# Moving bias loads, bias products and scatters in a two-layer mixture-of-experts kernel

### Which function is being tuned?

```python
t = xf * rsqrt(mean(xf * xf) + EPS) * norm_w
logits = t @ gate_w.T + gate_b
vals, idx = top_k(logits, 4)                      # 4 of 16 experts for each token
gates_k = softmax(vals)
h = einsum('mh,eoh->emo', t, w1) + b1[:, None, :] # b1: 16 x 512, the "up" bias
a = minimum(h[..., ::2], 7.0)
b = clip(h[..., 1::2], -7.0, 7.0)
act = a * sigmoid(1.702 * a) * (b + 1.0)
y = einsum('emi,edi->emd', act, w2) + b2[:, None, :]
return x + einsum('me,emd->md', G, y)             # G: gates_k, zero elsewhere
```

### What was edited?

Three things are moved, in both expert layers. The six pieces of the bias table are loaded behind the rows of slots 4 to 9 instead of slots 1 to 6. Thirteen slots instead of eight get their up bias by TensorE's product, so that ScalarE's copies begin at slot 13. The sixteen scatters of the last batch go out from GpSimd's slots 7 to 22 instead of 9 to 24; each is issued ahead of that slot's output scatter, and waits for row_to as before.

```diff
-        BY_PRODUCT = 8
+        BY_PRODUCT = 13
...
-            scatter_at = [9 + j for j in range(TPB * K)]
+            scatter_at = [7 + j for j in range(TPB * K)]
...
                     load_rows(n, place_of(n))
-                    if 1 <= t < 1 + GROUPS:
-                        if n == 1:
+                    if 4 <= t < 4 + GROUPS:
+                        if n == 4:
                             sp.wait_ge(ev("bias_stored"), 16)
-                        load_up_bias(t - 1)
+                        load_up_bias(t - 4)
```

### What did one profiled run look like?

The page is one execution under the profiler, slowest core; times in us unless marked ns, Lnnn a source line. Parts: engine busy times, 40 slices in busy tenths (PEclk is TensorE's granted clock), DMA queues, the critical chain, the costliest instruction groups (busy, mean ns, idle before and its releaser), DMA issues.

```text
span 863.9 us, 22245 instructions
## 1 busy us (share of the span) xinstructions
PE 660.8 (76%) x5316; PEld 383.9 (44%) x5316; DVE 645.7 (75%) x2163; ACT 489.3 (57%) x999; POOL 368.2 (43%) x517
## 2 busy tenths in 40 slices
PE   2212799899999717777888988887798989999910
PEld 2211466556666503223343344243565656666600
DVE  5899588768887664788788668846598867777757
ACT  2537377767777524257646545543367877777600
POOL 2676547855555504201201123341735864455510
PEclk9999999999999957889999999897899999999965
DMA  9966946865646263722220233452933654444168
GB/s 292 359 214 225 369 165 210 272 202 153 166 109 152 60 206 109 231 70 89 77 56 21 61 105 123 149 164 101 375 108 117 218 161 122 111 110 110 42 194 292
DMA packets 120914, 139.73 MB, mean 162 GB/s; under 512 B 46236, under 2 KB 102549, under 8 KB 120664
## 3 DMA queue, kind: packets, MB, share of 16 engines
q1 hardware_dynamic: 107064, 103.67, 39.4%
q0 software_dynamic: 13728, 34.64, 11.4%
HBM read 72.64 MB, written 63.46 MB: 158 GB/s over the span
## 4 chain that ended last, share of the span: by engine, by line
PE 47%; DVE 19%; issue 12%; DMA 7%; ACT 6%; POOL 4%; SPq 2%; POOLq 1%; DVEq 0%; ACTq 0%
PE banks L647 15%; PE banks L667 8%; PE banks L1703 3%; ACT w2s L1904 3%; PE banks L1679 3%; PE banks L1745 3%; PE banks L656 3%; PE banks L1633 2%; POOL x_rows L498 2%; PE banks L1656 2%; DVE X L1156 2%; DVE pbh L2063 2%; DMA arena<-y_rows 2%; PE banks L578 1%; POOL y_rows L526 1%
## 5 line engine op out<-in xcount | busy, mean ns | idle before, releaser
L526 POOL DMA_INDIRECT y_rows<-y,goal x158 | 164.5, 1041 | 161.4 <-DVE y L1120 60.8
L647 PE MATMUL banks<-w1s,rT 128*128 x684 | 170.5, 386 | 1.1 <-DVE w2s L896 1.1
L1904 ACT ACTIVATE w2s<-banks 128x1024 f32<-128x1024 f32 (+3 forms) x128 | 89.9, 702 | 97.0 <-PE banks L1687 95.1
L2063 DVE CUSTOM_DVE_ANT_0 pbh<-banks,maskq 128x128 bf16<-128x128 f32 (+3 forms) x256 | 113.2, 487 | 42.1 <-PE banks L1656 34.7
L667 PE MATMUL banks<-w2s,hsT 128*128 x948 | 129.8, 273 | 10.0 <-DVE hsT L1113 9.5
L1091 DVE TENSOR_SCALAR pbh<-banks 128x256 f32<-128x256 f32 x158 | 67.0, 424 | 80.4 <-ACT pbh L759 72.9
L784 ACT ACTIVATE banks<-arena 128x512 f32 x142 | 85.4, 601 | 44.0 <-DVE pbh L1091 37.2
L498 POOL DMA_INDIRECT x_rows<-row,row_to x80 | 85.8, 1073 | 42.3 <-DVE row_to L989 22.4
L667 PEld LDWEIGHTS banks<-w2s,hsT 128*128 128x128 f16 x948 | 83.8, 97 | 34.3 <-issue 22.4
L647 PEld LDWEIGHTS banks<-w1s,rT 128*128 128x128 f16 x684 | 63.6, 99 | 59.9 <-issue 6.3
L759 ACT ACTIVATE pbh<-banks 128x256 f32<-128x256 f32 x158 | 60.1, 381 | 38.0 <-PE banks L647 36.4
(11 more groups left out here) (292 smaller groups left out, 1154.1 us busy)
## 6 DMA issues: line engine op xcount, KB each, us to landing
row<-x_rows SPq DMA_DIRECT2D x81, 136.0 KB
arena<-in_w SPq DMA_DIRECT2D x16, 512.0 KB, 6.8
w1s<-y_rows SPq DMA_DIRECT2D x16, 512.0 KB, 4.9
arena<-y_rows SPq DMA_DIRECT2D x16, 512.0 KB, 8.0
arena<-b_rows SPq DMA_DIRECT2D x10, 768.0 KB, 8.0
qk_split<-w1s SPq DMA_DIRECT2D x48, 128.0 KB
arena<-qk_split SPq DMA_DIRECT2D x64, 96.0 KB, 2.3
w_lent<-w1s SPq DMA_DIRECT2D x10, 512.0 KB
```

The source lines that it names most:

```text
L526: pool.indirect_dma_start(y_rows[m], bass.IndirectOffsetOnAxis(ap=goal[:, n % NG, :], axis=0), y[:, n % NY, :], None, bounds_check=K * T - ...
L647: mm = pe.matmul(o, left[:, 2 * r + k, :], w1s[:, bass.ds(e, 1), k, w, :], start=False, stop=(k == HC - 1 and w == 1), skip_group_check=True)
L1904: act.activation(probs[j][:, 2 * pl:2 * pl + 2, :], banks[:, 2:4, 0:SEQ - j * P], ACT.Exp, scale=0.25).then_inc(s("exp"), 1)
L2063: dve.tensor_tensor_reduce(junk[:, (n * U + j) % 3, 0:W], query_bank[(n * U + j) % 3][:, 0:W], maskq[:, SEQ - W:], 1.0, -3e38, ALU.add, AL ...
```

### How long did it take before?

| what | value |
|---|---|
| time, median of 3 runs (lowest to highest) | 870.1 us (868.99 to 871.05) |
| the profiled execution: time, span | 865.67 us, 863.9 us |
| busy share of the span: TensorE, VectorE, ScalarE, GpSimd | 76%, 75%, 57%, 43% |
| first layer's slots start; slots 33 on start, after a wait | 85 us; 186 us |
| second layer: the rows of slot 33 on arrive | 707.8 us |
| DMA in the slice from 86.4 to 108.0 us, and the slice after | 369 GB/s, 165 GB/s |
| bias loads, both layers | 10 of 768 KB, 8.0 us from issue to landing (the two last pieces are smaller) |
| bias copies on ScalarE (L784) | 142, of 602 ns (median) |
| SyncE's row loads of slots 24 and 32, first layer, issued | 153.33 us, 175.88 us |
| GpSimd's goals of slots 20 and 28, which these wait for | 148.51 us, 169.73 us |

### What was expected?

The prediction took TensorE's first-layer wait for slot 4's rows, queued behind bias loads, as the bound. Bias loads 2 us, scatters 0.5 and products nothing gave -2.5 us, shaved to -2.1: 868.0 us, range 864.8 to 871.6.

### Did it help?

New time over old: 1.0035, so close to no change.

The changed kernel took 872.62 us (median of 20 runs, 869.02 to 876.93) against 869.51 us before (20 runs, 864.38 to 873.46): a ratio of 1.0035, with a 95% interval of 1.0019 to 1.0051. It is slower by about 3 us.

A forecast was written before the change was run, and what follows sets the result against it.

The forecast's parts named there:

- three terms: Moved bias loads gain 2 us, earlier scatters about 0.5 us in the second layer, five more bias products nothing.
- the way called strongest against it: GpSimd's two-slot lag delays goals that release row buffers; some 3 us reach TensorE, then 872.5 us; slower had chance 0.16.
- the last scatter would come 0 to 1.6 us earlier: At slot 7 GpSimd waits for destinations, then runs two slots behind; its last scatter comes 0 to 1.6 us earlier.
- SyncE, not GpSimd, paces the first layer's rows there: In the first layer SyncE sets the pace of the rows, so moving the scatters gains nothing there.
- TensorE run dry once in the first layer: After slot 2 TensorE waits 3.31 us for slot 4's rows, then six products take 2.76 us against 1.46.
- the half microsecond: In the second expert layer, the earlier scatters gain about 0.5 us.
- The bias loads were put at a gain of 2 us: Behind slots 4 to 9 they clear slot 4's backlog, 4.2 us at best; late rows of slots 6 to 9 leave 2.
- not half: Moving 4.1 MB between the rows of slots 5 to 10 takes 11 us, giving back half the bias-load gain.
- The products were put at nothing: Five bias products cost TensorE about 0.2 us each and free ScalarE of five 0.6 us copies; together nothing.

### Why was the prediction wrong: three terms mis-sized, and the way called strongest against it came true?

The forecast was 868.0 us, 2.1 us faster, in a range up to 871.6. The kernel took 872.62 us, 3.1 us more than before. The main cause that the runs show is the scatters: from slot 7 GpSimd waits 6.22 us for their destinations, its goals (the places of a slot's outputs, whose filling also frees a row buffer) come late, SyncE requests the rows of slot 18 about 2.4 us later, and that delay reaches the wait at slot 33. With the scatters back at slot 9 the kernel took 869.98 us, and with the goals taken seven slots ahead, scatters still from slot 7, 868.96 us, both about as fast as the kernel before. Scatters from slot 5 made it 878.79 us. But the scatters do not bring the loss alone: with only the bias loads put back behind slots 1 to 6, and the scatters still from slot 7, the kernel took 868.84 us. So, of the kernels with scatters from slot 7, the whole is slower beyond noise only where the bias loads are moved too; that the scatters have the larger share rests on the stretches of single traces.

**The scatters were put at a gain of 0.5 us; they cost about 2.6 us.** The prediction said that GpSimd would wait at slot 7 and run two slots behind, and that the last scatter would come 0 to 1.6 us earlier. That holds at its lower end: the first scatter went out at 132.01 instead of 132.84 us, the last at 172.90 instead of 172.75, in both kernels 41.69 us after the destinations were known. It then said that SyncE, not GpSimd, paces the first layer's rows there, and counted nothing. This is the step that failed. SyncE does pace them: it needs 42.5 to 44.3 us from slot 18 to slot 33 in every trace. But what starts that stretch was not asked. With scatters from slot 9 SyncE waits at slot 18 for the pad places and requests the rows 5.10 to 5.16 us after the destinations are known. From slot 7 it is held at slot 17 by the goal of slot 13 and is there after 7.33 to 7.59 us. The slack of 4.6 us that the goals of slot 20 had in the trace of before (goal at 148.51, load at 153.33 us) was slack late in the stretch; at its start, where the goal of slot 13 was filled at 127.19 us and the rows of slot 17 were requested by 127.75 us, there was less than the lag. The way named as the strongest against the forecast, GpSimd's lag reaching TensorE through the goals, with a time of 872.5 us, is what happened. That its time is met to 0.1 us is partly luck, as it counts neither the products' gain nor the bias loads' loss. The prediction also had TensorE run dry once in the first layer; the trace of before has further waits for rows, of 0.30 and 1.38 us at slots 33 and 34, and there the delay came out.

In the second layer the half microsecond was of the right size. TensorE's wait at slot 33 was 2.88 to 3.28 us in the three traces with scatters from slot 9, and 0.50 to 1.91 us in the four with them from slot 7. With thirteen products slot 8 to 33 took 70.29 and 70.32 us (GELU to GELU) with scatters from slot 9, and 69.23 to 69.67 us from slot 7; with eight products it did not show (70.25 and 71.26 us).

The size is less sure than the cause. Taking the move back gained 2.6 us by the medians and 0.44% by the ratios, making it alone cost 0.17% (interval -0.09 to 0.43%), and in the run with the bias loads back, the loss did not show (868.84 us). There SyncE was 1.2 us quicker to slot 33, and TensorE found the rows 1.68 us after it ran dry. In the changed kernel it waited 1.95 us and then ran its six products in 2.77 us, at a granted clock of 0.50, the lower of its two levels (1.2 and 2.4 GHz); with the scatters alone 3.66 us, and 2.77 us again. A wait of 2.06 us, with the scatters back at slot 9, was followed by 1.46 us, so the length of the wait alone does not say when the clock falls. Against that kernel, slot 13 to 33 of the changed kernel is 3.45 us longer: the rows of slot 33 are requested 1.9 us later after slot 13's GELU, and the lower clock takes 1.3 us.

**The bias loads were put at a gain of 2 us; they cost about 1.4 us.** The wait for slot 4 did shrink, from 3.31 to 0.92 us, and rows came late at slots 5 and 6, as forecast. But all of it was given back, not half: the three waits together take 3.31, 3.38, 3.75 and 4.13 us in the four traces with the loads behind slots 1 to 6, and 2.18, 3.89, 4.21 and 4.94 us in the four with them behind slots 4 to 9, and from slot 2 to slot 8 the first layer takes 21.4 us in the mean with the one order and 22.8 us with the other. Why nothing is gained can be read in the queue. With either order two bias pieces and a store of 512 KB lie between the rows of slot 4 and those of slot 6, only other pieces. In all eight executions the rows of slot 6 are turned at 104.66 to 105.76 us. What TensorE gains at slot 4 it waits for at slot 6. The loss on top is one of the clock. In the changed kernel the granted clock was 0.50 after this wait of 2.79 us (104.66 to 107.10 us), and from turning the rows of slot 6 to their up products it took 2.53 us; in the four traces with the old order it was 1.32 to 1.33 us, in the other three with the new order 2.53, 1.92 and 1.33 us. The Trainium skill says on the page "DMA: Bandwidth & Descriptors", section "Queues, rings and completion order", that each DMA engine takes the descriptors of a ring in their order; the trace agrees, with the rows of slot 6 landing 7.39 us after their issue. The other error was to take 3.31 us as the size of the wait: that trace had the longest one, and in the three other kernels with the old order it was 1.74 to 2.06 us at slot 4.

**The products were put at nothing; they gain 1.1 and 1.5 us up to slot 13 of the two layers, of which about 0.7 us is left at slot 33.** The five products do cost TensorE 0.2 us each. But one of the copies that go stood on the path of everything: in slot 10, ahead of ScalarE's two table loads. From slot 8 to slot 13 the first layer took 14.4 us instead of 15.54, the second 15.2 instead of 16.70, in every kernel with thirteen products and no lag there. The kernel with only this part took 866.65 us against 868.59 us before, a ratio of 0.9986 (0.9964 to 1.0008). So the gain in the whole is not clear of noise; the gain in the two stretches repeats in every such trace. It does not all last: in that kernel slot 8 to 33 took 70.92 us in the first layer, 71.68 before, but 70.29 us in the second, 70.25 before. There the rows of slot 33 were waited for 2.88 us, and the granted clock was 0.57 afterwards (707 to 711 us); before, after 3.22 us, it was 1.00 (707.8 to 710 us). The kernel with products and bias loads moved, and the scatters not, lost the 1.5 us in the same place (70.32 us).

**The sum.** Up to slot 33 of both layers the traces give 1.4 us for the bias loads, -0.7 for the products, and for the scatters 74.06 - 70.62 = 3.4 us in the first layer and 69.23 - 70.32 = -1.1 us in the second (slot 8 to 33, the changed kernel less the one with the scatters back). That is 3.0 us; measured were 3.1 us, with an interval of 1.7 to 4.4. Single traces do not carry such an agreement: by the same parts, products and scatters without the bias loads' move should be 1.6 us slower than before, and were 0.07% faster (interval -2.5 to 1.3 us). What is left open is an interplay: products and scatters without the bias loads' move took 868.84 us, products and bias loads without the scatters' move 869.98 us, and only all three together 872.6 us. Each interval is about 2 us to either side, and the clock after a wait falls in some executions and not in others, so these runs do not tell whether the parts add up. In the changed kernel's trace slots 2 to 8 of the second layer also took 18.1 us, where five of the eight traces have 16.7 to 16.9; the other two are the scatters alone and the goals ahead, so no one part explains it.

### What carries over to other kernels?

An engine that paces a stretch keeps any delay of its start, as SyncE did from slot 18 to slot 33: ask what releases its first instruction, not only who has slack in the middle. Work that waits for data must not be put ahead of work that others wait for, in an engine that runs in order; if it must come early, first take the work that others need, as the goals seven slots ahead did. Moving the bias loads within SyncE's queue helped only the rows that came ahead of them; look for the next row behind the same bytes before a shorter wait is booked as a gain.

### What did the runs show of the hardware?

- A table change on ScalarE took 1.28 us, and the next instruction followed within 0.02 us (in the trace with thirteen products alone, table load at 123.92 us, next at 125.22 us). The Trainium skill, "ScalarE: Activation LUTs", section "What ACT_TABLE_LOAD costs", gives 1283 ns and a drain of about 1380 ns for each change; the load agrees with this trace, the drain is not in it.
- An indirect scatter of 128 rows in the first layer's slots held GpSimd for 0.98 us and 0.30 us to the next instruction; a slot with two of them and a goal took 2.66 us in the trace of before. The same scatters took 1.43 us each from 77 to 87 us there, for a reason that stays open.
- Single executions of one kernel differed by more than the change: 864.38 to 873.46 us before. From slot 0 to slot 2 the second layer took 5.3 us in two of the eight traces and 7.1 to 7.4 us in six, with no tie to any part of the change; that alone is 2 of the 8 us between the two first traces.
